# Attention over 128 graphs, two layers: block moves split over two queues, residual and output one slot later, scores beside the values

**Profile.** One profiled execution on the slowest core, in us unless ns is written; L12 is line 12 of the kernel. 1 busy time (PEld: TensorE's weight loads), 2 busy tenths in 40 slices (PEclk: granted clock), 3 DMA queues, 4 the chain that ended last, 5 costly groups with the idle time before them and its releaser, 6 DMA issues.

```text
span 2004.2 us, 54921 instructions
## 1 busy us (share of the span) xinstructions
PE 1799.3 (90%) x22784; PEld 1430.0 (71%) x22784; DVE 1239.8 (62%) x1684; ACT 570.5 (28%) x785; POOL 656.4 (33%) x784
## 2 busy tenths in 40 slices
PE   6899999999899999998989899998999999999885
PEld 5677777777777777777767777777777777777764
DVE  3666666666667666666655566665665666666564
ACT  4232222332222332223332222222222222222210
POOL 1223323233223233234342233233333322322232
PEclk9899999999999999999989899999999999999887
DMA  5232333233233333224323333332332323323222
GB/s 171 70 88 84 90 97 91 85 91 93 84 91 96 87 90 93 87 83 145 107 86 84 87 87 89 87 84 81 100 86 81 94 83 90 92 85 85 66 78 64
DMA packets 116226, 180.99 MB, mean 90 GB/s; under 512 B 25248, under 2 KB 33568, under 8 KB 116000
## 3 DMA queue, kind: packets, MB, share of 16 engines
q1 hardware_dynamic: 116000, 177.44, 30.7%
HBM read 76.69 MB, written 33.55 MB: 55 GB/s over the span
## 4 chain that ended last, share of the span: by engine, by line
PE 74%; SPq 8%; issue 6%; DVE 5%; DMA 4%; POOL 2%; ACT 1%; POOLq 0%; DVEq 0%; ACTq 0%
PE ps_qk L395 12%; PE ps_qk L396 11%; PE ps_qk L397 11%; SPq L331 8%; PE ps_s L426 7%; PE ps_y L505 5%; PE ps_v L395 4%; PE ps_zt L395 4%; PE ps_v L397 4%; PE ps_zt L397 4%; PE ps_zt L396 4%; PE ps_v L396 4%; DMA p_t<-t_p 4%; DVE e_s L636 2%; DVE t_p L657 2%
## 5 line engine op out<-in xcount | busy, mean ns | idle before, releaser
L395 PE MATMUL ps_qk<-xt_h,wqk_l 128*128 128x512 f32 x1024 | 433.6, 423 | 14.8 <-DVE xt_l L662 9.6
L807 POOL TENSOR_SCALAR var_eps<-mean_var 128x1 f32<-128x1 f32 x128 | 29.6, 231 | 1245.7 <-DVE mean_var L760 1245.7
L396 PE MATMUL ps_qk<-xt_l,wqk_h 128*128 128x512 f32 x1024 | 416.2, 406 | 0.0
L397 PE MATMUL ps_qk<-xt_h,wqk_h 128*128 128x512 f32 x1024 | 415.0, 405 | 0.0
L534 ACT ACTIVATE k_x<-ps_qk,b_kx,half 128x512 f32<-128x512 f32 x256 | 185.2, 775 | 355.8 <-PE ps_qk L397 354.5
L395 PEld LDWEIGHTS ps_qk<-xt_h,wqk_l 128*128 128x128 f32 x1024 | 201.3, 197 | 81.4 <-issue 24.6
L505 PE MATMUL ps_y<-p_t,v_s 64*32 64x64 f32 x8192 | 118.8, 243 | 155.0 <-DMA p_t<-t_p 137.3
L768 POOL TENSOR_TENSOR e_s<-e_s,row_inv 128x1024 f32<-128x1024 f32 x128 | 243.9, 1905 | 13.2 <-DVE row_inv L653 13.2
L505 PEld LDWEIGHTS ps_y<-p_t,v_s 64*32 64x32 f32 x8192 | 97.1, 114 | 200.8 <-issue 200.7
L735 DVE TENSOR_TENSOR y_l<-ps_y,y_h 128x512 fp32r<-128x512 f32 x128 | 88.5, 691 | 241.8 <-ACT y_h L617 241.8
L397 PEld LDWEIGHTS ps_qk<-xt_h,wqk_h 128*128 128x128 f32 x1024 | 200.1, 195 | 49.0
(11 more groups left out here) (46 smaller groups left out, 2389.6 us busy)
## 6 DMA issues: line engine op xcount, KB each, us to landing
p_t<-t_p SPq DMA_DIRECT2D x1024, 64.0 KB, 2.0
x_in<-x_t SPq DMA_DIRECT2D x64, 256.0 KB, 3.1
x_res<-x SPq DMA_DIRECT2D x64, 256.0 KB, 3.0
hidden<-z_out SPq DMA_DIRECT2D x64, 256.0 KB, 2.2
x_in<-hidden SPq DMA_DIRECT2D x64, 256.0 KB, 3.2
x_res<-hidden SPq DMA_DIRECT2D x64, 256.0 KB, 3.0
out<-z_out SPq DMA_DIRECT2D x64, 256.0 KB, 2.2
w_stage<-wqkv SPq DMA_DIRECT2D x12, 512.0 KB, 5.9
```

Source lines behind the costliest of these rows:

```text
L395: nc.tensor.matmul(ps, lhs_l(t), rhs_h(t), start=(t == 0), stop=False)
L396: nc.tensor.matmul(ps, lhs_h(t), rhs_l(t), start=False, stop=False)
L397: last = nc.tensor.matmul(ps, lhs_h(t), rhs_h(t), start=False, stop=(t == KT - 1))
```

**Old kernel.**

| quantity | before |
|---|---|
| time, median of 3 runs (lowest to highest) | 2013.31 us (2004.4 to 2019.18) |
| time of the profiled execution, and its span | 2005.96 us, 2004.2 us |
| TensorE busy | 1799.3 us (90%) |
| VectorE, ScalarE, GpSimd busy | 1239.8, 570.5, 656.4 us |
| mean granted TensorE clock (1 is full speed) | 0.946 |
| chain that ended last: TensorE, SyncE's queue, DMA | 74%, 8%, 4% of the span |

**Computes.**

```python
def layer(x, Wqkv, bqkv, Wproj, bproj, adj):
    qkv = (x @ Wqkv + bqkv).reshape(b, n, 3, h, dh)
    q, k, v = jnp.transpose(qkv, (2, 0, 3, 1, 4))
    mask = adj + jnp.eye(n, dtype=adj.dtype) > 0
    scores = jnp.einsum('bhnd,bhmd->bhnm', q, k) * dh ** -0.5
    scores = jnp.where(mask[None, None], scores, jnp.finfo(scores.dtype).min)
    attn = jax.nn.softmax(scores, axis=-1)
    y = jnp.einsum('bhnm,bhmd->bhnd', attn, v)
    y = jnp.transpose(y, (0, 2, 1, 3)).reshape(b, n, e)
    return y @ Wproj + bproj

x = layernorm(x + layer(x, *weights0, adj))
x = layernorm(x + layer(x, *weights1, adj))
```

**Change tried.** The block moves are issued half by SyncE (first graph of a pair) and half by ScalarE (second graph). VectorE does the block transposes ahead of the low part of `y` rather than behind the mask and the maximum, and it adds the residual and takes the moments of a pair in the slot after. GpSimd's layer norm and SyncE's store of the output follow one slot later too. On TensorE the scores stand ahead of `ps_y` in slots 0, 1 and 3 of a group and behind it in slot 2. ScalarE takes the exponential between the two Q/K tiles of slot 3. SyncE, VectorE and GpSimd have their first eight slots of each layer outside the loop (`peel=1`). The diff, cut to its core:

```diff
@@ sync @@
             def shuffle():
-                for b in range(2):
-                    for nh in range(HALVES):
-                        for mh in range(HALVES):
-                            r_n, r_m = Q * (HALVES * b + nh), Q * (HALVES * b + mh)
-                            sp.dma_start(p_t[r_m:r_m + Q, nh, :, :], t_p[r_n:r_n + Q, mh, :, :]
-                                         ).then_inc(shuffled, LOADED)
+                for nh in range(HALVES):
+                    for mh in range(HALVES):
+                        sp.dma_start(p_t[Q * mh:Q * mh + Q, nh, :, :], t_p[Q * nh:Q * nh + Q, mh, :, :]
+                                     ).then_inc(shuffled, LOADED)
+            def store(s, plus):
+                sp.wait_ge(out_ready, s.count(plus + 1) + Z_CREDIT)
...
             def slot(s):
-                if s.has(LOAD):
...
-                    load_x(layer, row, (s.k + LOAD) % 4)
                 if s.has(1):
                     sp.wait_ge(t_ready, s.count(2))
...
                     shuffle()
-                sp.wait_ge(out_ready, s.count(1) + Z_CREDIT)
...
+                if s.has(-1):
+                    store(s, -1)
+                if s.has(1):
...
+                    sp.dma_start(x_res[(s.k + 1) % 2][:], sources[layer][bass.ds(row, P), :]
+                                 ).then_inc(res_loaded[(s.k + 1) % 2], LOADED)
+                if s.has(LOAD):
...
+                    load_x(layer, row, (s.k + LOAD) % 4)
@@ tensor, slot @@
                 next_tiles(s, QKM[s.p])
+                if not QKM[s.p]:
+                    next_scores(s)
                 pe.wait_ge(v_kept, s.count(1) + V_CREDIT)
                 pe.wait_ge(shuffled, s.count(1, MOVES))
...
                 last.then_inc(pv_done, 1)
-                next_scores(s)
+                if QKM[s.p]:
+                    next_scores(s)
@@ scalar @@
+            def shuffle():
+                for nh in range(HALVES):
+                    for mh in range(HALVES):
+                        act.dma_start(p_t[NODES + Q * mh:NODES + Q * mh + Q, nh, :, :],
+                                      t_p[NODES + Q * nh:NODES + Q * nh + Q, mh, :, :]).then_inc(shuffled, LOADED)
...
+                act.wait_ge(pv_done, s.count(1))
+                nc.scalar.copy(by_graph(y_h), y_of(ps_y)).then_inc(yh_kept, 1)
+                if s.has(1):
+                    act.wait_ge(t_ready, s.count(2))
+                    act.sem_inc(passed, 1)
+                    shuffle()
...
-                keep_tiles(s, QKB[s.p])
+                keep_tiles(s, QKB[s.p][:1])
                 if s.has(2):
                     act.wait_ge(shifted, s.count(3))
                     exp(s.k % 2)
+                keep_tiles(s, QKB[s.p][1:])
@@ vector @@
             def slot(s):
                 b = s.k % 2
+                if s.has(-1):
+                    add_residual(s, -1)
                 if s.has(1):
                     dve.wait_ge(exp_done, s.count(2))
-                    invert_sum(1 - b, s.count(2, SOFTMAX_STEPS))
+                    sum_rows(1 - b)
+                keep_v(s, 0)
+                if s.has(1):
+                    invert_sum(s.count(2, SOFTMAX_STEPS))
+                if s.has(AHEAD):
+                    keep_next_xl(s, 0)
+                if s.has(-1):
+                    moments(s, -1)
+                if s.has(1):
+                    dve.wait_ge(normed, s.count(2))
+                    dve.wait_ge(shuffled, s.count(1, MOVES))
+                    transpose_p(1 - b)
                 dve.wait_ge(yh_kept, s.count(1))
                 nc.vector.tensor_tensor(by_graph(y_l), y_of(ps_y), by_graph(y_h).bitcast(FP32),
                                         ALU.subtract).then_inc(yl_kept, 1)
...
                     add_mask(b)
                     find_max(b, s.count(3))
-                if s.has(1):
-                    dve.wait_ge(normed, s.count(2))
-                    dve.wait_ge(shuffled, s.count(1, MOVES))
-                    transpose_p(1 - b)
-                if s.has(2):
                     subtract_max(b, s.count(2, SOFTMAX_STEPS) + 1)
...
-            run_slots(dve, slot, loops=LOOPS - 1)
+            run_slots(dve, slot, peel=1)
@@ gpsimd, slot @@
+                if s.has(1):
+                    pool.wait_ge(inv_ready, s.count(2))
+                    normalise(1 - b)
                 pool.wait_ge(res_loaded[b], s.ring(0, 2))
                 nc.gpsimd.tensor_tensor(x_res[b][:], x_res[b][:], b_p[:, s.layer, :], ALU.add).then_inc(xb_ready, 1)
...
+                if s.has(-1):
+                    finish(s, -1)
```

More of the change, by code:

```diff
@@ L232, in has @@
             def has(self, plus):
-                return not self.fixed or self.count(plus) < SLOTS
+                return not self.fixed or 0 <= self.count(plus) < SLOTS
             def pair(self, plus):
@@ L242, in pair, with run_slots @@
                 return self.layer, self.j * (UNROLL * P) + (self.k + plus) * P
-        def run_slots(eng, slot, between=None, loops=LOOPS):
+        def run_slots(eng, slot, between=None, loops=LOOPS, peel=0):
             for layer in range(LAYERS):
-                with eng.Fori(0, loops) as j:
+                for j in range(peel):
+                    for k in range(UNROLL):
+                        slot(Slot(layer, j, k))
+                with eng.Fori(peel, loops) as j:
                     for k in range(UNROLL):
@@ L312, in _ @@
                 sp.dma_start(b_p[:, layer, :], weights[layer][3].unsqueeze(0).to_broadcast([P, E])).then_inc(bias_in, LOADED)
-            for m in range(2):
-                sp.dma_start(x_res[m][:], sources[0][m * P:(m + 1) * P, :]).then_inc(res_loaded[m], LOADED)
+            sp.dma_start(x_res[0][:], sources[0][0:P, :]).then_inc(res_loaded[0], LOADED)
             sp.dma_start(idn[:], ident).then_inc(ident_in, LOADED)
@@ L326, in shuffle @@
             def shuffle():
-                for b in range(2):
-                    for nh in range(HALVES):
-                        for mh in range(HALVES):
-                            r_n, r_m = Q * (HALVES * b + nh), Q * (HALVES * b + mh)
-                            sp.dma_start(p_t[r_m:r_m + Q, nh, :, :], t_p[r_n:r_n + Q, mh, :, :]
-                                         ).then_inc(shuffled, LOADED)
+                for nh in range(HALVES):
[4 more added lines that the diff above has]
+                sp.wait_ge(out_ready, s.count(plus + 1) + Z_CREDIT)
+                sp.sem_inc(passed, 1)
+                layer, row = s.pair(plus)
+                sp.dma_start(targets[layer][bass.ds(row, P), :], z_out[(s.k + plus) % 2][:]
+                             ).then_inc(stored[(s.k + plus) % 2], LOADED)
             sp.wait_ge(t_ready, 1)
@@ L372, in slot @@
                     load_w(s.layer + 1, P1)
-                sp.wait_ge(out_ready, s.count(1) + Z_CREDIT)
[L374 to L377, removed]
-                if s.has(2):
-                    layer, row = s.pair(2)
+                if s.has(-1):
+                    store(s, -1)
+                if s.has(1):
+                    layer, row = s.pair(1)
                     if layer > 0:
-                        sp.wait_ge(stored[s.k % 2], s.ring(2 - PAIRS, 2, 1))
+                        sp.wait_ge(stored[(s.k + 1) % 2], s.ring(1 - PAIRS, 2, 1))
                         sp.sem_inc(passed, 1)
-                    sp.dma_start(x_res[s.k % 2][:], sources[layer][bass.ds(row, P), :]
-                                 ).then_inc(res_loaded[s.k % 2], LOADED)
-            run_slots(sp, slot, loops=LOOPS - 1)
+                    sp.dma_start(x_res[(s.k + 1) % 2][:], sources[layer][bass.ds(row, P), :]
+                                 ).then_inc(res_loaded[(s.k + 1) % 2], LOADED)
+                if s.has(LOAD):
+                    sp.wait_ge(xt_kept, s.count(LOAD - 3))
+                    sp.sem_inc(passed, 1)
+                    layer, row = s.pair(LOAD)
+                    if layer > 0:
+                        sp.wait_ge(stored[s.k % 2], s.ring(LOAD - PAIRS, 2, 1))
+                        sp.sem_inc(passed, 1)
+                    load_x(layer, row, (s.k + LOAD) % 4)
+            run_slots(sp, slot, loops=LOOPS - 1, peel=1)
+            store(Slot(LAYERS - 1, LOOPS, UNROLL - 1), 0)
             for b in range(2):
@@ L584, in _ @@
             exp(1)
+            act.wait_ge(t_ready, 1)
+            shuffle()
             def keep_next_xh(s):
@@ L615, in slot @@
                     split_w(s.layer + 1, K1)
-                act.wait_ge(pv_done, s.count(1))
-                nc.scalar.copy(by_graph(y_h), y_of(ps_y)).then_inc(yh_kept, 1)
                 if switch and s.k == GROUP - 1:
@@ L648, in subtract_max, with sum_rows, invert_sum @@
                                         ALU.subtract).then_inc(shifted, 1)
-            def invert_sum(b, steps):
+            def sum_rows(b):
                 nc.vector.reduce_sum(row_sum[:], rows_of(e_s[b]), axis=AX.X).then_inc(dve_step, 1)
+            def invert_sum(steps):
```

(67 more changed lines are left out.)

**Effect.**

| quantity | before | after |
|---|---|---|
| time, median of 4 runs (lowest to highest) | 2013.88 us (2004.4 to 2019.18) | 1794.74 us (1793.77 to 1801.05) |
| profiled execution, its span | 2005.96, 2004.2 us | 1801.05, 1799.3 us |
| TensorE busy | 1799.3 us | 1740.4 us |
| span minus TensorE busy | 204.9 us | 58.9 us |
| mean granted TensorE clock | 0.946 | 0.990 |

A forecast was written before the change was run, and what follows sets the result against it. TensorE was taken to set the pace, its one large wait being for the block moves into p_t. 2013 - 137 (that wait) - 64 (clock) + 35 (waits for evicted values) = 1847 us; predicted 1850 us, range 1800 to 1910.

The forecast's parts named there:

- The direction, the wait and its size: TensorE before ps_y, nearly all slot 3: faster by over 1% (chance 0.92), the 137 us wait for block moves goes.
- The forecast's 4.4 us for four issues and the landing: Block moves into p_t after ps_y: four issues per queue, 4 x 0.59 + 2.03 us, against about 7 us of TensorE work.
- The clock: TensorE matmuls behind each pause: slow clock costs an estimated 2 us per pause, 32 x 2 = 64 us, which goes.
- The 35 us that were to come back: VectorE after slot 2 evicts the values late for ps_y of slot 3: 1 us of wait in each of 32 slots.
- the sum for slot 3: TensorE between the ps_y products of slots 2 and 3: two scores, projection and values take about 7 us.
- a net 166 us: Whole kernel: 137 us of wait and 64 us of clock go, some 35 us come back, from 2013 to 1847 us.
- The two queues: Block moves into p_t: issued four per queue, so that with the landing they take about 4.4 us after ps_y.
- The way to the other side: Late normalisation and transposes ahead of y's low part hold the projection: 128 waits, 230 us, 2040 us; chance of slower 0.04.

**Why the prediction was partly right and partly wrong.**

The main cause is shown: the wait of TensorE for the block moves went, 137.3 us in 36 waits to 3.1 us in one, because the blocks now land before the product of probabilities and values wants them. The block transposes end before the product that frees `p_t`, so the moves start as soon as it is done. With only the block transposes put back behind the mask and the maximum, the changed kernel took 1892.56 us instead of 1794.74. Its waits were then 11.8 us for the moves and 74.3 us for the evicted values: in the slot looked at the blocks landed 1.0 us after TensorE had nothing else to do, and the values came 1.2 us later still, because ScalarE had its late moves to issue ahead of the exponential.

**The direction, the wait and its size: right.** The forecast was that about 137 us of wait would go, and 134 went. The reason given was right too: in the old order the next product was due 7.2 us after the last one (632.0 to 639.2 in the trace, with scores, projection and values between), while mask, maximum, transposes, eight issues and the landing took until 643.5. The forecast's 4.4 us for four issues and the landing counts the last issue twice, as the 2.03 us run from its start; in the slot looked at the moves took 5.6 us, their issues being slower, and TensorE still did not wait.

**The clock: right.** The forecast put 64 us on the slow matmuls behind each pause; TensorE's busy time for the same 22784 matmuls fell by 58.9 us, and the mean granted clock rose from 0.946 to 0.990. Before, the scores behind a pause took 1.73 us against 0.95 us elsewhere. These are two stretches of the old kernel behind a wait of 3.97 us for the moves (stretch, length, busy time of TensorE, its weight loads, VectorE, ScalarE and GpSimd, then granted clock, DMA share, GB/s):

```profile
1005.00:1008.00 3.00, 3.00 (x129) 2.70 (x130) 0.74 (x2) 0.58 (x1) 3.00 (x3) 0.56 0.43 124
1008.00:1013.00 5.00, 5.00 (x22) 4.00 (x22) 2.39 (x2) 1.45 (x2) 5.00 (x3) 1.00 0.25 86
```

The granted clock was 0.56, close to the lower level, 1.2 of 2.4 GHz, and then 1.00. The Trainium skill, "TensorE: Matmul & The Clock Gate", Part 1, says that the throttled clock is the default and that activity releases it; the trace agrees as far as it goes, with 0.56 behind the wait and 1.00 in the next stretch, TensorE working all through both.

**The 35 us that were to come back: wrong.** This is the step that failed. The forecast was that VectorE, late after slot 2, would evict the values about 1 us too late in each of 32 slots. There were seven such waits, 10.0 us in all, and 9.2 us of them stand in the last four slots of the run; in the slots that the forecast meant, three waits of 0.3 us were left. The size of the delay was not the error: with the scores put back behind the product in every slot, the waits for the values were 35.9 us in 35 waits, and the time was 1820.78 us. As far as the forecast shows its working, what failed was the sum for slot 3, which took two scores, projection and values together as about 7 us of TensorE's work. Without the second scores the stretch between the two products took 7.2 us in the old kernel; with them it is 8.3 us in the changed one (571.85 to 580.19). So the second scores, 1.16 us between the values and the product, just where VectorE is late, were as good as left out. They cover the delay: in the trace the eviction ends 0.24 us ahead of the product.

**What the sum left out.** In the traces the span fell by 204.9 us: 134.2 (moves) and 58.9 (clock), less 10.0 for the values, are 183; 16.9 us more were waits of TensorE ahead of the same product for which the profile names no releaser, and 5 us were small ones. The waits view of the old kernel has them as

```profile
PE ps_y L505 <- issue: 17.2, 6, 4.4
```

and the changed kernel has 0.3 us of them. They are the same wait: in the trace the last block lands 0.09 us before each of these six products, of which four are in the last four slots of the run. The forecast removed a net 166 us, so 25 of the missing 39 us are the values and most of the rest is this. The remaining 14 us of the miss lie between the profiled executions and the medians, which fell by 219 us.

**The two queues: credited, but not needed.** The forecast counted four issues per queue. With all eight moves issued by SyncE again, the changed kernel took 1786.76 us, ratio 0.8907 (0.8887 to 0.8928) to the kernel before, against 0.8923 (0.8884 to 0.8962) for the change: no loss. Eight issues and the landing fit into the time that the early start opens, by about 1.1 us. In the old order the split alone was worth 116 us (1889.28 us), since there every issue counted. That kernel and the changed one with its transposes put back (1892.56 us) are level by their ratios, 0.9413 (0.9378 to 0.9449) and 0.9443 (0.9413 to 0.9472): the rest of the new order gained nothing without the early transposes. The Trainium skill, "DMA: Bandwidth & Descriptors", section "Issuing engines are not separate DMA queues", says that several issuing engines save only the sequencer's time, usually small beside the DMA itself. The first half fits: with the split alone a pause in slot 3 became 2.2 us shorter (4.4 to 2.2 us in the first layer, 3.9 to 1.7 us in the second), where four issues of 0.59 us take 2.4. The second does not hold for these eight moves in a row, and the measurement decides: their issues took 4.96 us in the old kernel (637.07 to 642.03 us), and the last block had landed 1.4 us after that.

**The way to the other side: a real danger, avoided by the rest of the change.** The forecast named late normalisation and transposes that hold the low part of `y`, about 230 us of waits and 2040 us in all. With the transposes moved ahead in the old order and nothing else changed, the kernel took 2252.83 us, 240.1 us of it in 110 waits for that low part. The waits were priced right, but the clock was not: TensorE was busy for 1886.6 us, 87 us more than in the old kernel, where the forecast had it gain 64 us. The change escapes it: GpSimd normalises as soon as the reciprocal is there, before bias, moments and output, and the waits for the low part were 7.9 us. It was not tried which of these moves on VectorE and GpSimd could be left out.

**What to carry to other kernels.**

Where one buffer is filled by a chain (normalise, transpose, issue, land) and freed by the engine that sets the pace, ask what the chain still has to do once the buffer is free: all that can be done before belongs before it, and then the speed of the issue may not matter (here eight issues on one queue cost no more than four on each of two). Here such a move paid only because the input of the early step was made early as well: the same transposes moved alone cost 12%; with the other engines' work put a slot later the whole change won 11%. Price a feared wait at the exact place in the order, with all that now stands between the two ends; a short piece of work (scores of 1.15 us here) was the difference between 35.9 us of waits and 10.0.

**What the runs showed of the hardware that was not expected.**

- What a pause cost in clock did not go by its length alone. Against the 1740.4 us for which TensorE was busy in the changed kernel, 35 waits of 1.0 us on average (35.9 us, scores behind the product) cost no busy time (1739.2 us); 31 of 2.4 us (74.3 us, transposes put back) cost 21 us, 0.7 us each; 36 of 3.8 us (137.3 us, the old kernel) cost 59 us, 1.6 us each. But 33 of 2.2 us (71.8 us, the old kernel with the issue split) cost 15 us, 0.5 us each, and 110 of the same 2.2 us (240.1 us, the old kernel with early transposes) cost 146 us, 1.3 us each. These are estimates, as each kernel has other waits too. Single pauses differ as well: behind one of 2.45 us the granted clock was 1.00 (558.3 to 563.0 us, transposes put back), behind one of 2.27 us it was 0.60 and then 0.50, the lower level (580.2 to 583.6 us, old kernel with early transposes). Why is open.
- Four issues on each of two queues took 2.46 and 2.69 us in one slot (transposes put back) and 3.82 us on both in another (the changed kernel), so the second queue did not always halve the time: on one queue eight issues took 4.96 us in a slot of the old kernel and 5.66 us in one of the changed kernel. What slows them was not tried.
- A DMA issue was work of the engine that issued it: with the transposes put back, four of them on ScalarE (2.46 us) put off the exponential by about 1.5 us, and this showed as a wait of TensorE for values that VectorE evicts, two engines away from the issues.
